# The ranking after a top-k search made in two batches, expert 0 first, and the first expert begun on half of its rows

### Which function is being tuned?

```python
scores = jax.nn.softmax(xt @ Wr, axis=-1)        # xt: 4096 x 256, after a layer norm
G, idx = jax.lax.top_k(scores.T, k)              # k = 1024 for each of 8 experts
X_in = xt[idx]
h = jax.nn.gelu(jnp.einsum('ekd,edh->ekh', X_in, W1) + b1[:, None, :], approximate=False)
X_e = jnp.einsum('ekh,ehd->ekd', h, W2) + b2[:, None, :]
contrib = (G[..., None] * X_e).reshape(E * k, D)
out = jnp.zeros((N, D), dtype=x.dtype).at[idx.reshape(-1)].add(contrib)
```

### Which lines change?

Ranks are made for expert 0 alone (32 scores in each partition), then, behind its list, for experts 1 to 7. Constants scaled by 1/128 let one subtraction give the low part of the slot, and rounding by a large constant gives the high part. The operands are read as they come from the search, without a scaled copy of the threshold. ScalarE issues one Gelu ahead of the first rows. TensorE has 15 matmuls (512 columns, bf16) that nothing reads, 6 ahead of the ranks of the second batch and 9 behind. In expert 0 the third and fourth quarter of the rows' columns are turned behind hidden group 1, into other banks.

```diff
-    b[:, B_TRI:B_TRI + P] = p[:, None] < p[None]
-    b[:, B_ONES:B_ONES + P] = 1
-    b[:, B_IOTA:B_IOTA + P] = p[None]
+    b[:, B_TRI:B_TRI + P] = (p[:, None] >= p[None]) * (-1 / P)
+    b[:, B_ONES:B_ONES + P] = 1 / P
+    b[:, B_IOTA:B_IOTA + P] = (2 * p[None] + 1 - P) / (2 * P)
...
-        slot_lo = sb("slot_lo", [P, NE, NT], f32)
+        slot_lo = sb("slot_lo", [P, NE, NT], bf16)
...
+        FIRST_TURNB = [bank[i] for i in (5, 6, 7, 6)]
...
# ScalarE
+                    if first and k == 1:
+                        for g in (2, 3):
+                            split_x(g, FIRST_TURNB[g])
...
-            for g in range(4):
-                split_x(g)
+            act.activation(preload[:, :], cf[:, 0:1], ACT.Gelu)
+            for g in range(2):
+                split_x(g, FIRST_TURNB[g])
             every_expert(tally, expert)
...
# TensorE
+            def ranks(first, end, batch):
+                n = (end - first) * NT
+                pe.wait_ge(same_ready, batch)
+                for to, mask, run in ((bank[3], over, cum_over), (bank[4], same, cum)):
+                    for lhs, rhs in ((B_TRI, mask), (B_ONES, run)):
+                        last = pe.matmul(to[:, 0:n], cb[:, lhs:lhs + P],
+                                         rhs[:, first:end, :].rearrange("p e t -> p (e t)"),
+                                         start=(lhs == B_TRI), stop=(lhs == B_ONES and to is bank[3]))
+                last = pe.matmul(bank[4][:, 0:n].rearrange("p (e t) -> p e t", t=NT),
+                                 cb[:, B_ONES:B_ONES + P],
+                                 cum_over[:, first:end, NT - 1:NT].broadcast_to([P, end - first, NT]),
+                                 start=False, stop=True)
+                last.then_inc(same_ranked, 1)
+            ranks(0, 1, 1)
...
+            def keep_awake(n):
+                for i in range(n):
+                    pe.matmul(HIDB[0][:, :], cb[:, B_ONES:B_ONES + P], cb[:, 0:CT], start=True, stop=True)
...
-                        tally.wait(xlo_ready, tally.n["xlo_ready"] - 2)
-                    if k == 3:
+                        tally.wait(xlo_ready, tally.n["xlo_ready"] - (0 if first else 2))
+                    if first and k == 2:
+                        for g in (2, 3):
+                            turn_x(g, FIRST_TURNB[g])
+                    if k == (LISTS_AT if first else 3):
                         tally.wait(xlo_ready, tally.n["xlo_ready"])
...
             for t in range(NT):
                 list_tokens(t)
-            for g in range(4):
-                turn_x(g)
+            keep_awake(6)
+            ranks(1, NE, 2)
+            keep_awake(9)
+            for g in range(2):
+                turn_x(g, FIRST_TURNB[g])
             every_expert(tally, expert)
...
# VectorE: 22 instructions over all experts (L1522 to L1567) give way to
+            def slots(first, end, batch):
...
+                for mask, way in ((over, ALU.is_gt), (same, ALU.is_equal)):
+                    step(dve.scalar_tensor_tensor(mask[:, first:end, :], scores[:, first:end, :], LIFT,
+                                                  at_thr, ALU.mult, way))
+                settle()
+                running(cum_over, over, first, end)
+                running(cum, same, first, end).then_inc(same_ready, 1)
+                dve.wait_ge(same_ranked, batch)
+                for i, mask in enumerate((over, same)):
+                    step(dve.scalar_tensor_tensor(ranked[:, i, first:end, :], ...
+                step(dve.scalar_tensor_tensor(own, ranked[:, 0, first:end, :],
+                                              UNRANKED + 1 / (2 * P) - 0.5, ranked[:, 1, first:end, :],
+                                              ALU.add, ALU.add))
+                settle()
+                step(dve.tensor_scalar(ranked[:, 0, first:end, :], own, ROUND, None, ALU.add))
+                settle()
+                step(dve.tensor_scalar(slot_hi[:, first:end, :], ranked[:, 0, first:end, :], -ROUND,
+                                       None, ALU.add))
+                settle()
+                step(dve.tensor_tensor(slot_lo[:, first:end, :], own, slot_hi[:, first:end, :],
+                                       ALU.subtract))
+                settle()
             dve.wait_ge(fresh_ready, 1)
+            slots(0, 1, 1)
...
             high_slots(0)
             for i in range(HOTS):
                 hot_slots(0, i)
             take_bias(0)
             take_list()
+            slots(1, NE, 2)
             for g in range(4):
-                low_x(g)
+                low_x(g, FIRST_TURNB[g])
             every_expert(tally, expert)
```

More of the change, by code:

```diff
@@ L60 @@
 LIFT = 2.0 ** 100
+UNRANKED = 64.0
+ROUND = 1.5 * 2.0 ** 23
 MAX_GROUPS = [(0, 3), (3, 3), (6, 2)]
@@ L260, in build_kernel @@
         above = copies[:, :, :].rearrange("p t m -> p (t m)").bitcast(bf16)[:, 0:N]
+        masks = above[:, 0:4 * NE * NT].rearrange("p (i e t) -> p i e t", i=4, e=NE)
+        over, same, cum_over, cum = (masks[:, i, :, :] for i in range(4))
+        ranked = copies[:, 8:14, :].rearrange("p (i a) m -> p i (a m)", i=3)\
+            .rearrange("p i (e t) -> p i e t", e=NE)
         signs = copies[:, :, :].rearrange("p t m -> p (t m)").bitcast(bf16)[:, N:2 * N - SCAN]
-        slot_lo = sb("slot_lo", [P, NE, NT], f32)
+        slot_lo = sb("slot_lo", [P, NE, NT], bf16)
+        fresh = sb("fresh", [P, NE * NT], f32)
         slot_hi = sb("slot_hi", [P, NE, NT], bf16)
@@ L274, in build_kernel @@
         carrier = sb("carrier", [P, 2], f32)
+        preload = sb("preload", [P, 1], f32)
         routing = ExitStack()
         gate_rest = sb("gate_rest", [P, NE, NT], f32, routing)
[L278 to L286, removed]
         tried = sb("tried", [P, ROUNDS], i32, routing)
@@ L299, in build_kernel @@
         ones = sb("ones", [P, P], f32, routing)
-        thr = sb("thr", [P, NE], f32, routing)
-        need = sb("need", [P, NE], f32, routing)
         routing.close()
@@ L387, in build_kernel @@
         same_ranked = sem("same_ranked")
-        taken_ready = sem("taken_ready")
-        taken_ranked = sem("taken_ranked")
-        slots_ready = sem("slots_ready")
         gates_split = sem("gates_split")
@@ L857, in split_w2, with split_x @@
                                ACT.Copy).then_inc(w2hi_ready, 1)
-            def split_x(g):
+            def split_x(g, turned=None):
                 h, d = g // KD, g % KD
                 tally.next(x_turned)
-                act.activation(xt[0][:, d, h * CT:(h + 1) * CT], TURNB[g % 2][:, :], ACT.Copy)\
+                act.activation(xt[0][:, d, h * CT:(h + 1) * CT], (turned or TURNB[g % 2])[:, :], ACT.Copy)\
                    .then_inc(xhi_ready, 1)
             def expert(e, has_next):
+                first = isinstance(e, int) and e == 0
                 for k in range(2 * MT):
@@ L1161, in list_tokens, with turn_x @@
                     last.then_inc(list_full, 1)
-            def turn_x(g):
+            def keep_awake(n):
+                for i in range(n):
+                    pe.matmul(HIDB[0][:, :], cb[:, B_ONES:B_ONES + P], cb[:, 0:CT], start=True, stop=True)
+            def turn_x(g, to=None):
                 h, d = g // KD, g % KD
@@ L1169, in turn_x @@
                 for t in range(TPC):
-                    last = pe.transpose(TURNB[g % 2][:, t * P:(t + 1) * P],
+                    last = pe.transpose((to or TURNB[g % 2])[:, t * P:(t + 1) * P],
                                         xg[:, h * TPC + t, d * P:(d + 1) * P], ident)
@@ L1521, in _ @@
             dve.wait_ge(thr_turned, 1)
-            step(dve.tensor_scalar(thr[:, :], bank[2][:, 0:NE], 1.0 / LIFT, None, ALU.mult))
-            settle()
-            at_thr = thr[:, :].rearrange("p (e a) -> p e a", a=1).broadcast_to(over_t)
             flat = "p e t -> p (e t)"
-            def running(to, mask):
-                return dve.tensor_tensor_scan(to[:, :, :].rearrange(flat), fresh[:, :],
-                                              mask[:, :, :].rearrange(flat), 0.0, ALU.mult, ALU.add)
@@ L1532, in _ @@
-            dve.tensor_tensor(over[:, :, :], scores[:, :, :], at_thr, ALU.is_gt)
-            step(dve.tensor_tensor(same[:, :, :], scores[:, :, :], at_thr, ALU.is_equal))
-            settle()
-            dve.wait_ge(fresh_ready, 1)
[L1536 to L1568, removed]
@@ L1569, in _, with running @@
-            dve.wait_ge(slots_ready, 1)
+            def running(to, mask, first, end):
+                return dve.tensor_tensor_scan(to[:, first:end, :].rearrange(flat),
+                                              fresh[:, first * NT:end * NT],
+                                              mask[:, first:end, :].rearrange(flat), 0.0, ALU.mult,
+                                              ALU.add)
+            def slots(first, end, batch):
+                n = end - first
+                at_thr = bank[2][:, first:end].rearrange("p (e a) -> p e a", a=1)\
```

(17 more changed lines are left out.)

### Where does the old version spend its time?

One profiled execution on the slowest core, in us unless ns is written; L12 is line 12 of the kernel. 1 busy time (PEld: TensorE's weight loads), 2 busy tenths in 40 slices (PEclk: granted clock), 3 DMA queues, 4 the chain that ended last, 5 costly groups with the idle time before them and its releaser, 6 DMA issues.

```text
span 798.6 us, 13820 instructions
## 1 busy us (share of the span) xinstructions
PE 698.4 (87%) x4446; PEld 500.8 (63%) x4446; DVE 579.8 (73%) x1281; ACT 374.7 (47%) x722; POOL 401.0 (50%) x435
## 2 busy tenths in 40 slices
PE   5689999899989989421199999999999999999996
PEld 3344445445444533210179979799797988979886
DVE  4856887878877868478478595886959769597662
ACT  3267587676758666452053261532515235152330
POOL 1045585657657575120615718367282662827415
PEclk9689999999999999655599999999999999999999
DMA  8552464457244460410103615335143452424304
GB/s 219 129 148 80 110 175 107 128 129 214 79 123 111 123 204 1 137 55 0 52 2 110 108 40 106 76 112 105 61 84 72 112 104 75 72 70 118 46 8 47
DMA packets 58693, 76.88 MB, mean 96 GB/s; under 512 B 7168, under 2 KB 46080, under 8 KB 58624
## 3 DMA queue, kind: packets, MB, share of 16 engines
q1 hardware_dynamic: 46368, 59.64, 27.4%
q0 software_dynamic: 12288, 16.79, 12.4%
HBM read 38.12 MB, written 16.78 MB: 69 GB/s over the span
## 4 chain that ended last, share of the span: by engine, by line
PE 75%; DVE 13%; issue 4%; POOL 4%; ACT 2%; DMA 1%; SPq 0%; DVEq 0%; POOLq 0%; ACTq 0%
PE bank L1203 23%; PE bank L1187 23%; PE bank L951 5%; PE bank L970 5%; PE bank L984 3%; PE bank L988 3%; PE bank L935 3%; PE bank L993 2%; DVE copies L1481 2%; PE bank L922 2%; DVE maxes L1307 2%; PE bank L1170 2%; PE bank L1008 1%; POOL res L1714 1%; DVE kst L1273 1%
## 5 line engine op out<-in xcount | busy, mean ns | idle before, releaser
L1203 PE MATMUL bank<-w2s,hid 128*128 128x256 f32 x1536 | 193.2, 285 | 3.9 <-issue 3.9
L1203 PEld LDWEIGHTS bank<-w2s,hid 128*128 128x128 f32 x1536 | 186.5, 192 | 7.2 <-issue 6.8
L1187 PE MATMUL bank<-xt,w1s 128*128 128x512 f32 x768 | 188.3, 400 | 0.0
L1705 POOL TENSOR_TENSOR sq<-ex 128x512 f32<-128x512 f32 x128 | 138.6, 1099 | 89.8 <-ACT ex L705 89.5
L1187 PEld LDWEIGHTS bank<-xt,w1s 128*128 128x128 f32 x768 | 142.2, 189 | 31.9
L872 ACT ACTIVATE hact<-bank,b1c 128x512 f32<-128x512 f32 x128 | 88.1, 689 | 107.4 <-DVE hid L1640 54.6
L1307 DVE TENSOR_REDUCE maxes<-bank 128x3 f32<-128x462 f32 (+1 forms) x192 | 102.0, 580 | 26.3 <-PE bank L951 25.8
L1783 POOL TENSOR_TENSOR carrier<-carrier 128x1 f32<-128x1 f32 x72 | 35.9, 498 | 160.0 <-DVE tok_next L1601 118.3
L1803 POOL DMA_INDIRECT out_dram<-y,tok_now x64 | 100.0, 1562 | 13.8 <-issue 11.2
L1640 DVE TENSOR_TENSOR hid<-hact,hid 128x512 fp32r<-128x512 f32 x128 | 94.6, 739 | 1.2
L863 ACT ACTIVATE xt<-bank 128x512 fp32r<-128x512 f32 x32 | 19.2, 598 | 153.2 <-PE bank L1170 153.2
(11 more groups left out here) (180 smaller groups left out, 883.4 us busy)
## 6 DMA issues: line engine op xcount, KB each, us to landing
qs<-qhi SPq DMA_DIRECT2D x64, 128.0 KB, 2.5
w1raw<-w_dram SPq DMA_DIRECT2D x8, 1024.0 KB, 8.2
w2raw<-w_dram SPq DMA_DIRECT2D x8, 1024.0 KB, 5.5
ks<-kst SPq DMA_DIRECT2D x96, 48.0 KB, 1.9
xc<-x_dram SPq DMA_DIRECT2D x8, 512.0 KB, 3.8
qs<-qlo SPq DMA_DIRECT2D x32, 128.0 KB, 2.5
xr<-x_dram SPq DMA_DIRECT2D x8, 512.0 KB, 5.4
out_dram<-x SPq DMA_DIRECT2D x8, 512.0 KB, 5.8
```

The lines of the kernel that those rows point to most:

```text
L1187: last = pe.matmul(HIDB[k % 4][:, :], w1s[a][:, at:at + P], xt[b][:, d, h * CT:(h + 1) * CT], start=(i == 0 and d == 0), stop=(i == 2 and ...
L1203: last = pe.matmul(YB[n % 2][:, 0:D], hid[a][:, m, n * P:(n + 1) * P], w2s[b][:, m * D:(m + 1) * D], start=(m == 0 and i == 0), stop=(m == ...
L1705: pool.tensor_tensor(sq[:, (quad % 2) * 4 + 2 * i + part, :], e, e, ALU.mult)\
```

### How fast was the old version?

| what | before |
|---|---|
| median of 3 runs | 800.64 us |
| the profiled execution | 800.44 us, of which the span is 798.6 us |
| TensorE matmuls busy | 698.4 us, 87% of the span |
| VectorE busy | 579.8 us, 73% |
| ScalarE busy | 374.7 us, 47% |
| TensorE busy, 380 to 390 us and 390 to 400 us | 1.61 us and 2.08 us of 10 |
| TensorE busy, 402 to 422 us | 20 us of 20 |
| granted TensorE clock, 330 to 402 us | 0.50 of full speed |
| granted TensorE clock, 402 to 406 us, then | 0.84, then 1.00 |

### Faster or slower?

The kernel now needs 0.89% less time.

The kernel takes 792.84 us (median of 4 runs, 791.92 to 794.42) against 800.20 us before: ratio 0.9911, 95% interval 0.9890 to 0.9931, so 7.4 us faster by the medians and 5.5 to 8.8 us by the interval. The profiled execution after took 791.92 us, its span is 790.1 us (798.6 before).

What follows compares the result with a forecast made beforehand. Where the change acts, one chain from threshold to first expert was taken to bound the kernel, with TensorE nearly idle. Terms 5.4 + 3.4 - 0.2 = 8.6 us gave 792.0 us, between 789.4 and 795.0.

Steps and rivals of the forecast that it cites:

- 5.4 us for the ranks: From the threshold's matmul to the first mask of slots: ranking expert 0 alone takes 3.1 us instead of 8.56, removing about 5.4.
- 3.4 for the start on half of the rows: Expert 0's start: two hidden groups (3.0 us) fit ahead of the second half's turning, plus some tenths; 3.4 us gained.
- 0.2 off for VectorE's queue: Expert 0: VectorE takes the second half's low parts before any hidden group; TensorE may run eight groups ahead, costing 0.2 us.
- the ranks of the other seven experts cost little: The second batch of ranks goes to VectorE while it waits for gathers, so it costs little; no size given.
- some tenths: Turning at a higher clock, against 1.97 us at 0.50, and a first stretch no longer at half speed add some tenths.
- The feared way to a slower kernel: Clock at 0.50 for most of expert 0's hidden groups: fourteen add 21 us, about 813 us; chance of slower 0.03.

### Why was the prediction right, and the term that was mis-sized?

The prediction was 792.0 us (789.4 to 795.0), faster; measured were 792.84 us against 800.20, a ratio of 0.9911 with an interval of 0.9890 to 0.9931. The sum was 5.4 us for the ranks, 3.4 for the start on half of the rows and 0.2 off for VectorE's queue, 8.6 us in all, taken from the 800.64 us known then; between the threshold and the second expert the profile shows 7.9 us gained. That the total came out near is in part luck: the ranks gave 0.85 us more than forecast, the early start with its deduction 1.55 us less.

The main cause of the gain is the rebuilt ranking of expert 0 alone: it shrank the chain from the threshold to the first mask of slots from 8.56 to 2.31 us. A kernel with this part alone took 793.29 us against 799.68 of the kernel before beside it (ratio 0.9927, interval 0.9905 to 0.9948), and its profile holds 6.3 of the 7.9 us. The prediction put 5.4 us on it: it left 3.1 us for the new ranks, about ten VectorE operations near 0.17 us and 1.4 us for starts, two scans and TensorE's round. Eight such operations took 1.38 us (two masks that don't depend on each other 0.30 together), the two scans, the round and the starts 0.93, so both parts were priced somewhat too high. How much of the gain comes from fewer operations and how much from ranking one expert instead of eight no run separates; the new operations took 5.2 us for the other seven experts, where the old ones took 8.56 for eight, so by this estimate both count.

That the ranks of the other seven experts cost little was right. They ran on VectorE from 380.73 to 385.95 us, while it waited for the first rows, which came at 388.13. From the first mask of slots to the turning of these rows it took 15.70 us, against 15.61 before.

The early start on half of the rows was sized well where TensorE is concerned: 3.4 us were forecast, and expert 0's hidden stage ended 3.64 us nearer to the first mask of slots (43.22 us behind it, before 46.86). But only 1.65 us of it reached the second expert. The step that failed is "since TensorE may run eight groups ahead of it, I take off only 0.2 us". The eight groups do keep TensorE from waiting inside the hidden stage, but the output stage also needs all low parts of the second weights. VectorE makes the last of them in its queue behind the twelfth of the 16 hidden groups, and that queue was full from 396.49 to 417.82 us, 21.33 us. Before, it was as long and ended 0.13 us ahead of TensorE's hidden stage: the lack of slack stood in the trace of the kernel before. So the output stage could come nearer only about as far as VectorE's first hidden group did (1.41 and 1.38 us). TensorE was done with the hidden stage at 415.69 and stood for 2.23 us. The rest of the 1.65 us, 0.24, is an output stage that was itself shorter (25.00 us, before 25.24), which no run explains. With these weights split in idle time ahead of the rows the wait was gone, and the way from the first mask to the second expert fell from 70.45 to 68.45 us (the whole to 788.72 us, of which 1.25 us in the profiled execution came from a stretch ahead of the threshold that the edit doesn't aim at); in that kernel the early start was worth 4.4 us (68.45 against 72.86 with all rows first) in place of 1.8 (70.45 against 72.23), some 1.1 of it from a later rise of the clock in the form without the early start. So 2.23 us in place of 0.2 is the mis-sized term.

The clock was mis-sized too: the prediction counted "some tenths" for it. The second half of the rows was turned in 0.88 us in place of 1.97, and the first 42 hidden matmuls took 10.01 us in place of 10.48. The 15 matmuls that nothing reads have a part in it: with the early start but without them the first two hidden groups took 4.92 us in place of 3.03 and stood in front of the second half, and from the first mask of slots to the second expert it took 73.26 us in place of 70.45 (the whole 794.69 us). With neither it took 72.02 us, and with the unread matmuls (and the early Gelu) but all rows first 72.23. In that last kernel TensorE idled between the two halves of the rows, and the granted clock fell from 1.00 to 0.50 (1.2 GHz) before the second half, which then took 1.97 us to turn. The Trainium skill, on its page "TensorE: Matmul & The Clock Gate", section "HAM oscillation — how this bites in real kernels", tells of the same pattern: a wait for data between bursts of matmuls lets the clock drop, and the next burst begins slow. The trace agrees, with 0.50 of full speed in the two microseconds ahead of the second half. That the early start is what keeps the clock up is not shown: with all rows first the clock fell 0.4 us after the first half was turned, and the full change starts its hidden groups 1.74 us after it. These stretches are of one execution each, and the medians of the kernels with both, with all rows first and with neither (792.84, 793.16, 793.29 us) lie within their spread.

The feared way to a slower kernel, expert 0 at half clock because its start is interrupted, didn't come: the clock stayed at 1.00 from 386 us on, through the 1.74 us in which TensorE waited for the low parts of the first half. A mild form of it is what the kernel without the unread matmuls showed.

### What carries over to other kernels?

Where one chain runs alone between two busy stages, cut its data first: only what the next stage's first unit needs, the rest in the waits of the chain. When a stage is made to start earlier, look at every engine that feeds its end, not only at the one that starts: here VectorE's queue took back 2.2 of 3.6 us, and work moved out of that queue into its idle time gave 2.0 back. Work that only keeps the clock up brought nothing that shows without the early start, and the early start lost without it; try each alone and both together, and more than one execution of each.

### What did the runs show of the hardware?

- The granted clock fell at different moments behind the same work. TensorE turned the first half of the rows in 1.09 to 1.10 us at 1.00. With all rows first the clock fell 0.4 us after that (TensorE had been idle for 2.95 us ahead of it); with all rows first and the second weights early it held for 3.0 us (idle for 1.56 us ahead). In the full change, idle for 1.59 us ahead and 1.74 us behind, it stayed at 1.00.
- The early Gelu had little to gain: in the kernel before, the table load took 1.28 us at 402.51, but ScalarE's first gelu then still waited 0.18 us for TensorE, so the load was off the chain. With the ranks alone rebuilt the first gelu began right at the end of the load (395.56 us), so there it may cost a little. The Trainium skill, page "ScalarE: Activation LUTs", section "What ACT_TABLE_LOAD costs", gives about 1283 ns for the load, which the trace confirms. No kernel was run without the early Gelu and nothing else changed.
- A VectorE subtraction of 128x512 took 1.55 us in expert 0 while GpSimd multiplied values, and 0.68 us once GpSimd was idle; a cast behind it took 1.71 us against 0.42. Together that is 2.2 of the 21.33 us of VectorE's queue, before and after the change alike. What they contend for was not isolated.
